# Dense rows read by head group, masks of the second scores as selects on GpSimd, and another order on VectorE, in an attention and routed-experts kernel

## The chip, the cores and the metric

The kernel runs on one core of a Trainium2 chip. A core has TensorE (matmul, written PE in the profile, its weight loads PEld), VectorE (DVE), ScalarE (ACT), GpSimd (POOL) and SyncE (SP, which here only issues DMAs), and sixteen DMA engines that they share. The metric is the device time of one execution in microseconds, the median of several runs. Lower is better.

## What is computed

One transformer block on 32 sequences of 256 rows of 128 numbers. First causal attention with 16 heads of 8 numbers and a position bias with a slope per head, then a routed feed-forward stage with 8 experts of which each row takes two:

```python
Q = (x @ W_Q.T).reshape(b, s, H, HD).transpose(0, 2, 1, 3)      # K, V likewise; x is normalised
attn = jnp.einsum('bhqd,bhkd->bhqk', Q, K) / jnp.sqrt(jnp.float32(HD))
slopes = 1.0 / (2.0 ** 8) ** ((jnp.arange(H, dtype=jnp.float32) + 1) / H)
rel = jnp.minimum(pos[None, :] - pos[:, None], 0).astype(jnp.float32)
bias = slopes[:, None, None] * rel[None, :, :]
attn = jnp.where(causal[None, None], attn + bias[None], -jnp.inf)
attn = jax.nn.softmax(attn, axis=-1)
out = jnp.einsum('bhqk,bhkd->bhqd', attn, V)                    # then out @ W_O.T, added to x
# feed-forward: xn = rms-normalised layernorm of x; top 2 of 8 experts per row
vals, idx = jax.lax.top_k(xn @ Wg + bg, K)
y = jax.nn.silu(a) * b @ W2_e + b2_e                            # a, b = xf @ W1a_e + b1a_e, xf @ W1b_e + b1b_e
```

## The kernel before

The program has two parts. Part A is attention and routing, batch by batch; part B reads the routed rows expert by expert. The change touches part A alone.

**Pipeline.** Part A is software-pipelined. `iteration(i, h)` runs for i from -3 to 35 and for two halves h = 0, 1; iterations 6 to 25 are a hardware loop over an even and an odd one (a pair). Each engine has its own `iteration` (SP from L381, GpSimd L467, ScalarE L486, VectorE L715, TensorE L902), runs its list strictly in order, and is tied to the others by semaphores. A batch has 16 heads in four groups of four; half 0 handles the heads 0 to 7 of batch i, half 1 the heads 8 to 15.

**Scores twice.** Scores are made by matmuls with the four heads of a group side by side. The *first scores* (`for_max`, rows `qd` as weights, `km` as moving data, 512 columns, queries on partitions) only give each query's maximum: VectorE's `maxima` (L580) reduces them. The maxima are split in a high and a low part (`split_maxima`), transposed on TensorE (L946), copied by ScalarE to `maxT` and put by a DMA into rows of `qm` (L402). The *second scores* (`for_exp`, weights `kd`, moving data `qm`, keys on partitions) then come out with the maximum already subtracted, and ScalarE exponentiates them into `pk0`, `pk1` (L496). Each set comes in three steps u = 0, 1, 2 of two banks b: u = 0 is the diagonal block of the later keys (512 columns for four heads), u = 1 and 2 are two groups whose diagonal blocks are 256 columns a bank. Six PSUM banks serve both sets in turn.

**Masks.** Ahead of every score matmul a matmul of the identity with a table of 0 and -1e30 (`mask`, L820 for u = 0 with 512 columns, L823 for the others with 256) starts the accumulation in the bank, so that what lies in the future is -1e30.

**Weighing.** `weigh_values` (L862, L865) multiplies the exponentials of the half before with the values, c = 0 for four heads and c = 1 for the next four. It stands behind `for_max(0)` of the next half and waits for the exponentials. ScalarE copies the result to `oT`, TensorE transposes it (L1011, at the end of a half), and VectorE's `weighted_values` (L598, L600) divides by the sum of the exponentials into `on`. The transposes of the maxima at L946 wait for `on`, since both use the same bank.

**Rows in memory.** The score operands are laid out through an image in device memory: projected rows are split in `hi` and `lo` (ScalarE L516, VectorE L566), written by three DMAs (`write_roles`, L375 to L379), and read back as 96 rows of roles and heads. `read_masked` (L359) reads `km` or `qm` with four DMAs, one for each head group of 24 rows, in two runs of 2 KB a row, into a buffer in which all other heads stay zero. `read_dense` (L350) reads `qd` or `kd` with one DMA over the four groups, 4 KB a row. SP's order in a half is: the reads, then the maxima's row, and in half 0 the image writes of the batch after next. `qm` and `kd` are read in half 0, `km` and `qd` in half 1 for the batch whose first scores begin at the next iteration.

**Routing.** After attention each pair of batches gives four tiles of rows. VectorE computes their statistics; GpSimd turns variances into a scale (`scale_group`, L442 to L450, seven operations in a chain, half 1 of odd iterations); VectorE writes scaled rows to `xrows` (`scaled_rows`, L642 to L647, half 1 of even ones), TensorE transposes them (L874) and multiplies with the router's weights (L880). VectorE picks two experts in twelve small steps in half 0 of the odd iteration, and its half 1 computes slots (`places_of_rows`). GpSimd then sends the rows with eight indirect DMAs (`send_rows`, L459), four at the end of the odd iteration and four at the start of the even one. `xrows` may be overwritten when all eight have landed (semaphore `scattered`).

## Time and profile before

| | us |
|---|---|
| median of 3 runs | 1171.35 |
| lowest and highest | 1166.96, 1172.6 |
| the profiled execution | 1182.27 |
| its span, first to last instruction | 1180.4 |

| engine | busy us in the span | share |
|---|---|---|
| TensorE, matmul | 962.4 | 82% |
| TensorE, weight load | 727.3 | 62% |
| VectorE | 732.5 | 62% |
| ScalarE | 506.6 | 43% |
| GpSimd | 359.7 | 30% |

The busy times are of the whole program. A stretch is better read by a view of its own: a window gives busy times, the clock that TensorE was granted (1.00 is 2.4 GHz, 0.50 is 1.2 GHz), and the mean share of the sixteen DMA engines in use; a list of waits says which engine stood idle until whose instruction; a timeline gives starts and lengths in order. The profile is of one execution, which took 11 us more than the median.

### The profile page before, as it was taken

How to read it: one execution, taken by the hardware profiler on the slowest of the kernel's cores; microseconds unless marked ns; L12 is line 12 of the kernel's file. 1: busy time of each engine (PE TensorE's matmuls, PEld its weight loads, DVE VectorE, ACT ScalarE, POOL GpSimd, SP SyncE). 2: the span in 40 equal slices, each digit the busy share in tenths (PEclk: the TensorE clock that was granted, in tenths of full speed). 3: DMA queues.
4: the chain of work that ended last, by engine and by line, in shares of the span. 5: the costliest groups of instructions: out<-in, count | busy, mean ns of one | idle time of the engine just before them, and what ended most of it. 6: DMA issues, size and time to landing. Idle time of an engine off the chain costs nothing. (4 is left out here: it accounts for less than half of the span.)

```text
span 1180.4 us, 25451 instructions
## 1 busy us (share of the span) xinstructions
PE 962.4 (82%) x7236; PEld 727.3 (62%) x7237; DVE 732.5 (62%) x2005; ACT 506.6 (43%) x958; POOL 359.7 (30%) x467
## 2 busy tenths in 40 slices
PE   1388898988898989889889883299999999999940
PEld 0255565655665656556656552288888888888830
DVE  3355586866777677668757564265665656566638
ACT  0044454544454444445435450244444444444425
POOL 3000113421442243134213235224444333334430
PEclk9688999999999999989989895599999999999975
DMA  5544434434443443334354340621111112111139
GB/s 133 159 141 137 138 129 129 146 113 142 136 135 123 137 137 134 114 127 139 119 186 136 118 165 31 209 56 55 55 56 56 55 55 62 56 54 54 37 106 347
DMA packets 96995, 136.28 MB, mean 115 GB/s; under 512 B 12453, under 2 KB 67109, under 8 KB 96613
## 3 DMA queue, kind: packets, MB, share of 16 engines
q1 hardware_dynamic: 87864, 116.87, 31.4%
q0 software_dynamic: 9088, 18.89, 4.7%
q8 instruction: 21, 0.34, 0.1%
q14 instruction: 22, 0.17, 0.0%
HBM read 86.43 MB, written 52.72 MB: 118 GB/s over the span
## 5 line engine op out<-in xcount | busy, mean ns | idle before, releaser
L580 DVE TENSOR_REDUCE negmax<-sc 128x2 f32<-128x512 f32 (+1 forms) x384 | 246.8, 685 | 149.6 <-PE sc L852 144.7
L496 ACT ACTIVATE pk<-sc 128x512 f32<-128x512 f32 x384 | 209.0, 600 | 73.3 <-PE sc L852 70.0
L1290 PE MATMUL ab_ps<-xhl,w_now 128*128 128x512 f32 x936 | 235.4, 401 | 3.2 <-DVE w_now L1249 2.7
L1153 POOL DMA_INDIRECT expert_outputs<-ys,result_now x156 | 149.3, 957 | 245.8 <-DVE ys L1255 208.2
L852 PE MATMUL sc<-km,qd 128*128 128x512 f32 x384 | 147.8, 467 | 69.8 <-DMA qd<-roles 69.8
L1290 PEld LDWEIGHTS ab_ps<-xhl,w_now 128*128 128x128 f32 x936 | 170.8, 189 | 36.9 <-DVE w_now L1249 4.0
L1181 ACT ACTIVATE sa<-ab_ps,bias_now 128x512 f32<-128x512 f32 x156 | 107.5, 689 | 191.2 <-PE ab_ps L1290 188.3
L1226 DVE SCALAR_TENSOR_TENSOR hT<-ab_ps,bias_now,sa 128x512 f32<-128x512 f32 x156 | 117.0, 750 | 99.9 <-ACT sa L1181 79.9
L1311 PEld LDWEIGHTS y_psb<-w,hT 128*128 128x128 f32 x1248 | 145.3, 192 | 4.7 <-issue 1.4
L852 PE MATMUL sc<-qm,kd 128*128 128x512 f32 x384 | 146.6, 463 | 0.0
L1311 PE MATMUL y_psb<-w,hT 128*128 x1248 | 145.7, 275 | 1.0 <-DVE hT L1226 1.0
L423 POOL TENSOR_SCALAR var_eps<-mean_var 128x2 f32<-128x2 f32 x32 | 6.1, 190 | 417.7 <-DVE mean_var L551 417.7
L502 ACT COPY oT<-x 128x512 f32<-128x512 f32 x64 | 37.5, 586 | 208.2 <-PE x L865 208.2
L459 POOL DMA_INDIRECT expert_inputs<-xrows,slot_now x112 | 109.2, 975 | 41.5 <-issue 41.5
L852 PEld LDWEIGHTS sc<-km,qd 128*128 128x128 f32 x384 | 63.6, 198 | 87.4 <-DMA qd<-roles 80.1
L823 PE MATMUL sc<-cb 128*128 128x256 bf16 x512 | 99.1, 275 | 0.0
L862 PE MATMUL x<-pk,va 128*32 128x256 f32 x1024 | 90.4, 429 | 0.0
L820 PE MATMUL sc<-cb 128*128 128x512 bf16 x256 | 80.8, 399 | 0.0
L852 PEld LDWEIGHTS sc<-qm,kd 128*128 128x128 f32 x384 | 65.2, 197 | 12.5 <-issue 2.2
L823 PEld LDWEIGHTS sc<-cb 128*128 128x128 bf16 x512 | 45.1, 99 | 19.7 <-issue 15.4
L865 PE MATMUL x<-pk,va 128*32 128x128 f32 x1024 | 56.4, 295 | 0.0
L1255 DVE TENSOR_TENSOR ys<-y_psb,b 128x512 f32<-128x512 f32 x39 | 27.0, 692 | 44.4 <-PE y_psb L1311 44.4
(131 smaller groups left out, 1171.7 us busy)
## 6 DMA issues: line engine op xcount, KB each, us to landing
roles<-hi SPq DMA_DIRECT2D x64, 256.0 KB
km<-roles SPq DMA_DIRECT2D x128, 96.0 KB
qd<-roles SPq DMA_DIRECT2D x32, 384.0 KB
qm<-roles SPq DMA_DIRECT2D x128, 96.0 KB
kd<-roles SPq DMA_DIRECT2D x32, 384.0 KB
xg<-expert_inputs SPq DMA_DIRECT2D x39, 264.0 KB, 2.9
roles<-lo SPq DMA_DIRECT2D x32, 256.0 KB
yg<-expert_outputs SPq DMA_DIRECT2D x32, 256.0 KB, 4.2
```

The source lines that it names most:

```text
L459: nc.gpsimd.indirect_dma_start(xs_dram, bass.IndirectOffsetOnAxis(slots[:, choice, t:t + 1], 0), rows[:, t, choice, :], None).then_inc(sca ...
L496: nc.scalar.activation(out.rearrange("p g q -> p (g q)"), bank2(u, b), ACT.Exp).then_inc(exp_ready, 1)
L580: reduce(dst, src, AX.X, ALU.max, negate=True).then_inc(max_ready, 1)
L820: nc.tensor.matmul(bank, ident_bf, pattern, start=True, stop=False, skip_group_check=True)
L823: nc.tensor.matmul(diag, ident_bf, pattern[:, 0:2 * P], start=True, stop=False, skip_group_check=True)
L852: nc.tensor.matmul(bank_of(u, b), dense[:, par, 2 * p + (b if u == 0 else u - 1), block], moving, start=False, stop=True, skip_group_check ...
L862: nc.tensor.matmul(X[1][32 * head:32 * head + 32, c * S:(c + 1) * S], va[:, par, 0, first_head + head, :], pk0[:, p, c, head, :], start=Tr ...
L1153: nc.gpsimd.indirect_dma_start(ys_dram, bass.IndirectOffsetOnAxis(result_now[:, 1 - s, t:t + 1], 0), ys[:, 1 - s, t, :], None).then_inc(y_ ...
L1181: nc.scalar.activation(sa[:, c % 2, :], ab_ps[c % 2][0][:, :], ACT.Silu, bias=bias_now[:, s, c:c + 1]).then_inc(silu_ready, 1)
L1226: stt(hT[:, s, c, :], ab_ps[c % 2][1][:, :], bias_now[:, s, FC + c:FC + c + 1], sa[:, c % 2, :], ALU.add, ALU.mult).then_inc(h_ready, 1)
L1290: last_i = nc.tensor.matmul(ab_ps[c % 2][ab][:, :], w1_now[:, s, wpart, ab, c * P:(c + 1) * P], xhl[:, s, xpart, :], start=m == 0, stop=m ...
L1311: last_i = nc.tensor.matmul(y_psb[o][:, t * D:(t + 1) * D], hT[:, o, c, t * P:(t + 1) * P], w2[:, bass.ds(e[0] * F + c * D, D)], start=c = ...
```

## The change

**Dense rows.** `qd` and `kd` become one buffer `dense`, ordered by parity, head half, queries or keys, and group. `read_dense` now issues one DMA for each head group, 24 rows in two runs of 2 KB, into it. The semaphores count eight DMAs instead of five for each read.

**Masks.** `masks_for_exp` keeps its waits but masks only where `masked_at` holds: the group of heads 0 to 3 (half 0, u = 0 bank 0 and both banks of u = 1), whose slopes are steepest. For the other twelve heads the score matmul starts the accumulation itself, and GpSimd's new `clear_future` sets the exponentials of the future to zero in place (affine selects). TensorE waits for semaphore `cleared` in `weigh_values`, but for the first four heads.

**GpSimd.** `scale_group` is one pow instead of seven operations; VectorE's copy of the variance (L630) becomes a multiply-add that prepares it. The eight indirect DMAs are sent as 1, 4, 1 and 2, between the selects.

**VectorE.** `weighted_values` comes first in each half, `scaled_rows` comes ahead of the second maxima, and the doubling of the rows stays where it was, as `rows_twice`.

```diff
             lo = sba("lo", [P, 2, S], fp32r)
-            qd = sba("qd", [P, 2, NC, S], fp32r)
-            kd = sba("kd", [P, 2, NC, S], fp32r)
+            dense = sba("dense", [P, 2, 2, 2, 2, S], fp32r)
...
-                def read_dense(buf, first_block, par, placed):
-
-                    sp.dma_start(buf[0:ROLES, par, :, :].rearrange("r c s -> r (c s)").bitcast(fp32),
-                                 image[par, first_block:first_block + 3, :, :].rearrange("b (r g) x -> g (b r) x", g=NG)
-                                 ).then_inc(placed, 16)
+                def read_dense(w, par, placed):
+
+                    for g in range(NG):
+                        first = g * ROLES // NG
+                        sp.dma_start(dense[first:first + ROLES // NG, par, :, w, :, :].rearrange("r p c s -> r p (c s)").bitcast(fp32),
+                                     rows_of(w, par)[g]).then_inc(placed, 16)
...
+                def clear_future(i, h, u):
+
+                    for b in range(2):
+                        if h == 0 and 0 == (b if u == 0 else u - 1):
+                            continue
+                        pool.wait_ge(exp_ready, 6 * (2 * i + h) + 2 * u + b + 1)
+                        pool.sem_inc(turn_p, 1)
+                        pk = pk1[:, h, b, :, :] if u == 0 else pk0[:, h, u - 1, 2 * b:2 * b + 2, 0:P]
+                        nc.gpsimd.affine_select(pk, pk, [[0, NG if u == 0 else 2], [1, P]], ALU.is_ge, 0.0, base=0,
+                                                channel_multiplier=-1).then_inc(cleared, 1)
...
                 def iteration(i, h, even):
+                    if within(i - 1 + h):
+                        clear_future(i - 1 + h, 1 - h, 2)
+                    if h == 0 and even and (not isinstance(i, int) or 6 <= i):
+                        send_rows(i - 1, 1, 4)
+                    if h == 1 and even and (not isinstance(i, int) or 6 <= i):
+                        send_rows(i - 1, 6, 2)
+                    if within(i):
+                        clear_future(i, h, 0)
+                        clear_future(i, h, 1)
...
                     if h == 1 and sends_at(i, even):
-                        send_rows(i, 0)
+                        send_rows(i, 0, 1)
...
                     if h == 0 and even and (not isinstance(i, int) or 6 <= i):
-                        send_rows(i - 1, 1)
+                        send_rows(i - 1, 5, 1)
...
-                    pick(0)
-                    if within(i + 1):
-                        maxima(g, 0)
-                    pick(1)
                     if h == 0 and within(i - 2):
                         weighted_values(i - 1, 1)
                     if h == 1 and within(i - 1):
                         weighted_values(i, 0)
-                    pick(2)
+                    pick(0)
+                    if within(i + 1):
+                        maxima(g, 0)
+                    pick(1, 2)
...
+                def masked_at(h, u, b):
+
+                    return h == 0 and 0 == (b if u == 0 else u - 1)
...
-                        mask(bank2(u, b), causalT, u, 0)
+                        if masked_at(h, u, b):
+                            mask(bank2(u, b), causalT, u, 0)
...
+                def weigh_values(n, g, p, par, c):
                     pe.wait_ge(exp_ready, 6 * g + 4 + 2 * c)
+                    if p == 0 and c == 1:
+                        pe.wait_ge(cleared, 9 * n + 3)
+                    if p == 1:
+                        pe.wait_ge(cleared, 9 * n + (9 if c else 7))
```

**Order on TensorE.** From the weighing of the second four heads in half 1 of an even iteration on, in the straight-line iterations behind the loop, which have the loop's order. `sc` is the score banks, `cb` the mask table, `pk` the exponentials. Before:

```order
L862 MATMUL x<-pk,va 32x256 x4
L865 MATMUL x<-pk,va 32x128 x4
L820 MATMUL sc<-cb 128x512 x2
L852 MATMUL sc<-qm,kd 128x512 x2
L946 MATMUL x<-cf,parts 16x128 x2
L823 MATMUL sc<-cb 128x2x128 x2
L852 MATMUL sc<-km,qd 128x512 x2
L823 MATMUL sc<-cb 128x2x128 x2
L852 MATMUL sc<-qm,kd 128x512 x2
L899 MATMUL x<-wv,xnT 128x128 x2
L823 MATMUL sc<-cb 128x2x128 x2
```

After:

```order
L884 MATMUL x<-pk,va 32x256 x4
L887 MATMUL x<-pk,va 32x128 x4
L869 MATMUL sc<-qm,dense 128x512 x2
L968 MATMUL x<-cf,parts 16x128 x2
L835 MATMUL sc<-cb 128x2x128 x2
L869 MATMUL sc<-km,dense 128x512 x2
L869 MATMUL sc<-qm,dense 128x512 x2
L921 MATMUL x<-wv,xnT 128x128 x2
L835 MATMUL sc<-cb 128x2x128 x2
L869 MATMUL sc<-km,dense 128x512 x2
```

The masks ahead of both second scores (`qm`) are gone; those ahead of the first scores (`km`) stay.

**Order on GpSimd.** From the start of an even iteration. Before:

```order
L459 DMA expert_inputs<-xrows,slot_now 73216x132 x4
L423 TENSOR_SCALAR var_eps<-mean_var 128x2
L426 TENSOR_TENSOR rstd<-var_eps,cf 128x2
L423 TENSOR_SCALAR var_eps<-mean_var 128x2
L426 TENSOR_TENSOR rstd<-var_eps,cf 128x2
L442 TENSOR_SCALAR dev<-var_now 128x4
L443 TENSOR_TENSOR dev<-dev,cf 128x4
L444 TENSOR_TENSOR dev<-dev 128x4
L445 TENSOR_TENSOR dev<-dev,var_now 128x4
L447 TENSOR_SCALAR dev<-dev 128x4
L448 TENSOR_TENSOR dev<-dev,cf 128x4
L450 TENSOR_TENSOR scale<-dev 128x4
```

After:

```order
L458 AFFINE_SELECT pk<-pk 128x2x128 x2
L446 DMA expert_inputs<-xrows,slot_now 73216x132 x4
L458 AFFINE_SELECT pk<-pk 128x512
L446 DMA expert_inputs<-xrows,slot_now 73216x132
L458 AFFINE_SELECT pk<-pk 128x2x128 x2
L446 DMA expert_inputs<-xrows,slot_now 73216x132 x2
L458 AFFINE_SELECT pk<-pk 128x512 x2
L458 AFFINE_SELECT pk<-pk 128x2x128 x2
L425 TENSOR_SCALAR var_eps<-mean_var 128x2
L428 TENSOR_TENSOR rstd<-var_eps,cf 128x2
L458 AFFINE_SELECT pk<-pk 128x2x128 x2
L458 AFFINE_SELECT pk<-pk 128x512
```

Eight sends with nothing between become four, one and two between selects, with the last one, or first, at the end of the odd iteration. Each select stands behind the exponential that it clears.

**Order on VectorE.** Half 1 of an even iteration. Before:

```order
L580 TENSOR_REDUCE negmax<-sc 128x4 x2
L598 RECIPROCAL rden<-x 128x16
L600 TENSOR_TENSOR on<-x,rden 128x128
L625 COPY mv_all<-mv 128x4
L630 COPY var_now<-mv 128x2
L547 BN_STATS stats<-xs 128x6 x2
L551 BN_AGGR mean_var<-stats 128x2 x2
L580 TENSOR_REDUCE negmax<-sc 128x2 x2
L642 TENSOR_SCALAR xrows<-xs,mv_all,scale 128x128 x4
L645 COPY xrows<-result_row 128x8
L647 COPY xrows<-xrows 128x4x128
L580 TENSOR_REDUCE negmax<-sc 128x2 x2
```

After:

```order
L604 RECIPROCAL rden<-x 128x16
L606 TENSOR_TENSOR on<-x,rden 128x128
L586 TENSOR_REDUCE negmax<-sc 128x4 x2
L631 COPY mv_all<-mv 128x4
L636 TENSOR_SCALAR var_now<-mv 128x2
L553 BN_STATS stats<-xs 128x6 x2
L557 BN_AGGR mean_var<-stats 128x2 x2
L649 TENSOR_SCALAR xrows<-xs,mv_all,scale 128x128 x4
L586 TENSOR_REDUCE negmax<-sc 128x2 x2
L656 COPY xrows<-result_row 128x8
L658 COPY xrows<-xrows 128x4x128
L586 TENSOR_REDUCE negmax<-sc 128x2 x2
```

`rden` and `on` stand ahead of the first maxima, and the four scaled rows ahead of the second ones.

## Rows read from the trace of the kernel before

**Rows 1.** The page's busy times: engine, busy us, share of the span, instructions.

```profile
span 1180.4 us, 25451 instructions
PE 962.4 (82%) x7236; PEld 727.3 (62%) x7237; DVE 732.5 (62%) x2005; ACT 506.6 (43%) x958; POOL 359.7 (30%) x467
```

**Rows 2.** Windows, eight pairs of iterations: length, busy us by engine, clock, DMA share, GB/s.

```profile
240.34:566.68 326.34, 288.72 (x2448) 194.72 (x2448) 232.69 (x752) 157.05 (x328) 100.58 (x152) 0.96 0.40 131
```

**Rows 3.** Waits in those eight pairs: who waited for whom, total us, times, longest.

```profile
PE sc L852 <- DMA qd<-roles: 22.4, 8, 3.7
DVE negmax L580 <- PE sc L852: 56.0, 32, 4.9
PE x L946 <- DVE on L600: 9.8, 8, 1.2
PE x L874 <- DVE xrows L642: 2.7, 8, 0.4
DVE mv L620 <- DVE stats L614: 2.8, 16, 0.2
DVE mean_var L551 <- DVE stats L547: 2.4, 16, 0.2
```

**Rows 4.** Timeline of TensorE at an odd start: start us, us, what [idle before <-releaser].

```profile
318.74 0.59 PE L820 MATMUL sc<-cb 128*128 128x512 bf16 x2
321.35 0.73 PE L852 MATMUL sc<-km,qd 128*128 128x512 f32 x2 [2.02 <-DMA qd<-roles]
```

**Rows 5.** Timeline of SP's DMA issues: start us, us from first to last issue, count.

```profile
307.01 0.40 SPq L375 DMA_DIRECT2D roles<-hi  x1
312.41 1.56 SPq L359 DMA_DIRECT2D km<-roles  x4
314.02 0.66 SPq L350 DMA_DIRECT2D qd<-roles  x1
```

**Rows 6.** Windows of three short stretches, columns as in rows 2.

```profile
314.00:315.00 1.00, 1.00 (x10) 0.89 (x9) 1.00 (x3) 0.71 (x2) 0.66 (x1) 1.00 0.70 209
316.00:317.50 1.50, 1.50 (x12) 1.22 (x12) 1.50 (x3) 0.79 (x3) 0.00 (x0) 1.00 0.28 87
324.00:325.50 1.50, 1.50 (x4) 0.83 (x4) 0.61 (x3) 0.69 (x2) 0.00 (x0) 0.50 0.26 106
```

**Rows 7.** Timeline of TensorE: masks (L820, L823), scores (L852) and what follows.

```profile
303.14 0.61 PE L820 MATMUL sc<-cb 128*128 128x512 bf16 x2
303.39 0.82 PE L852 MATMUL sc<-qm,kd 128*128 128x512 f32 x2
304.05 0.38 PE L946 MATMUL x<-cf,parts 128*16 128x128 f32 x2
304.27 0.38 PE L823 MATMUL sc<-cb 128*128 128x256 bf16 x2
304.40 0.71 PE L852 MATMUL sc<-km,qd 128*128 128x512 f32 x2
304.95 0.59 PE L814 MATMUL x<-xnT,wq 128*128 128x256 f32 x2
```

**Rows 8.** GpSimd's groups over the whole run: busy us, mean ns, idle before.

```profile
L476 POOL MEMSET qm<- 128x8192 f32 x1 | 6.9, 6924 | 0.3 <-POOLq L1381 0.3
L448 POOL TENSOR_TENSOR dev<-dev,cf 128x4 f32<-128x4 f32 x16 | 16.1, 1006 | 2.7 <-POOL dev L447 0.5
```

**Rows 9.** Timelines of ScalarE, TensorE and GpSimd where an even batch's second half begins.

```profile
308.90 1.09 ACT L496 ACTIVATE pk<-sc 128x512 f32<-128x512 f32 x2 [0.96 <-PE sc L852]
...
311.04 0.61 PE L862 MATMUL x<-pk,va 128*32 128x256 f32 x8
...
311.36 0.96 POOL L459 DMA_INDIRECT expert_inputs<-xrows,slot_now  x1 [0.30 <-issue]
```

**Rows 10.** Timeline of VectorE in the second half of an even iteration.

```profile
313.59 1.29 DVE L580 TENSOR_REDUCE negmax<-sc 128x2 f32<-128x512 f32 x2
314.80 1.11 DVE L642 TENSOR_SCALAR xrows<-xs,mv_all,scale 128x128 f32 x4
```

89 lines of the change are left out of this document (40 added, 49 removed).

## The prediction

> **What bounds the kernel now.** I read the page's busy shares first [rows 1]: TensorE is busy for 82% of the span, VectorE for 62%, so TensorE or what it waits for sets the time of most stretches. The page's slices show two parts, attention with routing up to about 705 us and the experts behind it. The change touches only the first. There the work repeats every two batches (an even and an odd iteration), so I took eight such pairs together: 326.34 us [rows 2], that is 40.8 us a pair, with VectorE busy for 232.69 / 8 = 29.1 us of each and a mean clock of 0.96.
>
> Then the waits of those eight pairs [rows 3]. TensorE waits 22.4 us (2.8 a pair, once in each) for the dense rows `qd`, 9.8 us (1.2 a pair) for the weighted values `on`, and 2.7 us (0.34 a pair) for the scaled rows. VectorE waits 56.0 us for scores. It also waits for its own results, in small pieces, of which 2.8 + 2.4 us stand in the rows; with the shorter ones I put that at 1.5 us a pair, so VectorE's own floor is about 29.1 + 1.5 = 30.6 us.
>
> The wait for `qd` costs twice. Its matmul could run when its masks had, from 319.3, and starts at 321.35 [rows 4]; a stretch behind it is granted 0.50 of the clock, the 1.2 GHz level [rows 6], after TensorE had stood idle. The mean of 0.96 [rows 2] means that 0.04 x 40.8 = 1.6 us of full-speed time a pair are lost to that. So one late transfer costs 2.8 + 1.6 = 4.4 us a pair.
>
> **Why it is late** is the step on which most rests. The four masked reads are issued from 312.41 and the dense one at 314.02 [rows 5], and the rows land at about 321.2, 8.8 us after the first issue. While masked reads run, the DMA engines are 0.70 busy and move 209 GB/s; behind them, with only a dense read left, 0.28 and 87 GB/s, and in the next half, where only the dense read of the other kind is under way, 0.26 and 106 GB/s [rows 6]. 0.26 of sixteen engines is four of them: the dense read, whose outermost dimension is the four head groups, is carried by four engines, while a masked read of 24 rows keeps about eleven or twelve busy. Its 384 KB take 384 / 104 = 3.7 us at that rate and stand on engines that have masked packets too.
>
> **The change, part by part.**
>
> *Dense reads in four pieces.* Each piece has the form of a masked read. At 209 GB/s the 384 KB take 1.9 us, not 3.7. The price is issue time on SP: four masked reads take 1.56 us, one dense read 0.66 [rows 5], so eight of one form take 3.1 us, 0.9 more, twice in an iteration. The data flow beside the issues, so the last landing is the first issue + 3.1 us + about 2 us for the last piece, 5.1 us against 8.8 now. TensorE needs it, after its own gain below, about 1 us earlier than now, 6 us after the first issue at 312.41. The image writes begin at 307.01 [rows 5], and the tail of the earlier dense read no longer lies beside them. I take the whole wait as gone: -2.8 and -1.6 us a pair. Bounds: it could keep 1.0 us (landing 1.5 us later than reckoned), or start no earlier at all (the first rival). Of what SP does behind the longer issues, the maxima's row (one DMA) is the first to be late; it is used half an iteration on, so 0.9 us of delay are covered by that distance.
>
> *Masks that go.* Of the masks of second scores, one of 512 columns and two of 256 go in the first half of a batch and two and four in the second, so 6144 columns a pair. From the start of a group with two masks of 512 to the next work is 0.91 us, of one with masks of 256 it is 0.68 [rows 7]: 0.23 us for 512 columns, so 12 x 0.23 = 2.8 us a pair at most. At least it is what lies between the start of two masks and that of their scores, 0.25 us for 512 columns each [rows 7], so 6144 / 1024 x 0.25 = 1.5 us. I take 2.3, nearer to the first, because the weight loads of two scores in a row have only each other to hide behind. All of it lies on TensorE's path.
>
> *Selects on GpSimd in their place.* Eighteen a pair, six of 512 elements and twelve of 256. No row shows a select. From below, the nearest row is the memset, 6.92 us for 8192 elements, 0.85 ns each: 0.22 and 0.43 us. From above, the pow of four elements in 1.01 us [rows 8] shows that a slow operation costs a microsecond before elements count; twice the memset's rate with 0.2 us of fixed cost gives 0.63 and 1.07 us. I take 0.45 and 0.7, so 12 x 0.45 + 6 x 0.7 = 9.6 us a pair. GpSimd loses five short operations and one pow in exchange (about 2 us) and stands idle for two thirds of a pair now. What counts is the last select before the weighing matmuls. Exponentials end at 309.99 and the second four heads are weighed from 311.04 [rows 9]: 1.05 us between. Two selects of 0.45 us of which the first runs beside the second exponential end 0.5 us after it, so nothing is added. A select of 256 elements costs nothing up to about 0.8 us. The Trainium skill (GPSIMD Engine Reference, section 3.1) gives about 2.6 cycles an element for two-input work; an estimate from it is 0.55 us for 256 elements. No run here shows it, and the sum would be the same by it.
>
> *Weighted values first on VectorE, scaled rows earlier.* The 1.2 us that TensorE waits for `on` are there because a maximum of 1.29 us [rows 10] runs first. But VectorE has 30.6 us of work in a pair that shrinks to some 34, and the odd batch has the twelve steps of picking, so it arrives late there whatever it begins with. I give 0.3 of the 1.2 us as gained.
>
> *The scatters.* Eight indirect DMAs a pair, 1.26 us apart. Now they end at 312.32 [rows 9]. After the change five are issued in the first half, and two wait behind selects that wait for the last exponentials (309.99, about 0.4 us earlier then): 309.6 + 0.5 + 2 x 1.26 = 312.6. The scaled rows overwrite what is sent, and they now stand ahead of the second maximum, at about 313.5 instead of 314.80 [rows 10]. With about 1.3 us from the issue's end to landing that is 313.9, so VectorE waits 0.4 us and the second maximum comes 0.4 + 1.15 us later. The second scores behind it then wait. I count +0.9 us a pair for both (bounds 0 and 2).
>
> Sum for a pair: 40.8 - 4.4 - 2.3 - 0.3 + 0.9 = 34.7 us. TensorE's own floor is 40.8 less all waits (2.8 + 1.6 + 1.2 + 0.3) less 2.3 of masks, 32.6, and VectorE's 30.6 + 0.4 = 31, so 34.7 leaves 2.1 us a pair in which one of two nearly full engines waits for the other. There are 16 pairs: 16 x 6.1 = 98 us. At the start, where batches wait for one read after another, some 3 us more. The profiled execution takes 1182.3 us (span 1180.4), 11 us over the median of 1171.35, and I lower the median by what the profile gives: 1171 - 101 = 1070.
>
> **The rivals.**
>
> *The dense reads land no earlier.* If the low DMA rate is the rate of the memory rows and not of four engines, four pieces take as long and are issued 0.9 us later. Then the wait and its clock stay, and only the masks come off, in part eaten by TensorE's earlier arrival: about -1.5 us a pair, 1147 us. Against it: the same share of 0.26 at two places with other traffic and without [rows 6].
>
> *Selects of over 0.8 us for 256 elements.* At 1.2 us two of them end 1.9 us after the second exponential, 0.8 too late in each of four halves, and VectorE's slack takes none of it: 34.7 + 3.2 = 37.9, 1117 us.
>
> *GpSimd and VectorE slow each other.* The change puts 9.6 us of streaming from on-chip memory on GpSimd beside VectorE. If what VectorE does from there and not from the scores (about a third of 29.1 us) took a tenth more, a pair would take 1 us more: 1086 us. The Trainium skill (GPSIMD Engine Reference, section 8) names such contention for VectorE's two-input work and its two-port modes. No row here has both.
>
> *The engines fit better.* If the 2.1 us in which they wait for each other shrink to 0.6, a pair takes 33.2: 1046 us.
>
> *Slower than before.* The selects again, at a price from which they decide. The gain of 6.1 us a pair is 1.5 a half; it is used up when the second select ends 1.05 + 1.5 = 2.6 us after the exponential, so when one of 256 elements takes over 1.6 us (6 ns an element). At 2.0 us the time is 1171 + 16 x 4 x 0.8 = 1222. For it: no row shows a select, and 1.01 us for four elements shows how slow this engine can be. Against it: that is a pow, and the memset runs at 0.85 ns.
>
> **How the numbers follow.** Likeliest case 0.60 (1050 to 1095), dense reads no earlier 0.10, slow selects 0.10, contention 0.08, better fit 0.07, slower than before 0.05. Predicted: 1070. The range of 1040 to 1125 takes in all but the dense reads that don't change, the slower case and edges of the others. A measurement of this kernel tells some 0.5% (6 us) from no change. Faster by more 0.94, within 0.01, slower 0.05.
>
> **What the profile after would show.** TensorE's wait for dense rows under 3 us in eight pairs; no stretches of 106 GB/s at 0.26; a clock of 0.99 or 1.00 in the loop; pairs of 33.5 to 36 us; selects under 0.8 us for 256 elements with no wait of the weighing matmuls for GpSimd; VectorE over 80% busy in the loop, with a short wait ahead of the scaled rows for the scatters. A pair above 37 us, or a clock still at 0.96, makes the prediction wrong; so does a wait for `cleared` that is the longest of TensorE's.

## The result, and the profile after

| | us | ratio to before, 95% interval |
|---|---|---|
| before, median of 4 runs beside it | 1169.15 | |
| changed kernel, median of 4 runs | 1153.64 (1151.57 to 1154.92) | 0.987 (0.9824 to 0.9917) |
| forecast | 1070, range 1040 to 1125 | |

The change makes the kernel 1.3% faster. I had forecast 8.5%, and the time lies outside the range. The profiled execution took 1151.57 us (span 1149.8), 2 us under its median. That of before is 13 us over the median beside it, so the two traces lie 30.6 us apart where the medians lie 15.5, and part of the difference between the two traces below belongs to that one execution of before.

The page of the changed kernel, its busy times and one of its costliest groups (columns as in rows 1 and, for the group, count, busy us, mean ns, idle before):

```profile
span 1149.8 us, 25647 instructions
PE 942.1 (82%) x6886; PEld 723.2 (63%) x6949; DVE 748.9 (65%) x2005; ACT 500.4 (44%) x958; POOL 465.2 (40%) x659
...
L869 PE MATMUL sc<-km,dense 128*128 128x512 f32 x384 | 152.2, 479 | 19.7 <-DMA dense<-roles 19.7
```

The wait for dense rows is 19.7 us in the whole run, where the page before shows 69.8. The selects are there, 288 of them. TensorE's share of the span is 82% as before [rows 1], which says nothing of what it waits for now. Seven pairs of the loop, the window that answers to rows 2:

```profile
248.64:529.81 281.17, 245.34 (x1988) 169.92 (x2016) 209.78 (x659) 134.26 (x287) 134.12 (x217) 0.93 0.44 133
```

That is 281.17 / 7 = 40.2 us a pair. It was 40.8, and I had forecast 34.7. VectorE is busy for 209.78 / 7 = 30.0 us of a pair (29.1 before), and the mean clock is 0.93, lower than the 0.96 of [rows 2]. The waits of the same seven pairs, which answer to rows 3:

```profile
DVE xrows L649 <- DMA expert_inputs<-xrows,slot_now: 18.1, 7, 3.2
...
PE x L896 <- DVE xrows L649: 16.1, 7, 2.9
...
PE x L884 <- POOL pk L458: 7.3, 7, 1.1
...
PE x L968 <- DVE on L606: 4.5, 7, 0.6
...
PE sc L869 <- DVE negmax L586: 2.2, 7, 0.3
```

TensorE's wait for dense rows, 2.8 us a pair in [rows 3], is not in the list. Instead VectorE waits 18.1 / 7 = 2.6 us a pair for the scatters to land, and TensorE 2.3 us for the scaled rows behind them. It waits 7.3 / 7 = 1.0 us a pair for selects and 0.6 for the weighted values (1.2 in [rows 3]).

The time can be placed by the transposes of the scaled rows on TensorE, one in a pair. The timeline before, for the first of all and for two in the loop, eight pairs apart:

```profile
155.24 0.63 PE L874 MATMUL x<-cf,xrows 128*128 128x128 f32 x4 [0.43 <-DVE xrows L642]
...
275.08 0.66 PE L874 MATMUL x<-cf,xrows 128*128 128x128 f32 x4 [0.33 <-DVE xrows L642]
...
605.09 1.09 PE L874 MATMUL x<-cf,xrows 128*128 128x128 f32 x4 [5.46 <-DVE xrows L642]
```

and the same ones after:

```profile
130.56 0.63 PE L896 MATMUL x<-cf,xrows 128*128 128x128 f32 x4 [0.68 <-DVE xrows L649]
...
248.64 0.66 PE L896 MATMUL x<-cf,xrows 128*128 128x128 f32 x4 [2.10 <-DVE xrows L649]
...
573.76 1.09 PE L896 MATMUL x<-cf,xrows 128*128 128x128 f32 x4 [5.65 <-DVE xrows L649]
```

The changed kernel is 24.7 us ahead at the first (155.24 - 130.56), where no scatter has been sent yet, 26.4 us at the second (275.08 - 248.64), and 31.3 us at the last (605.09 - 573.76). So of the 30.6 us by which the two spans differ, 24.7 are won while the pipeline fills, and 4.9 in the eight pairs between the last two, 0.6 us each. If 5 of the 13 us by which the trace of before is over its median lie in these pairs, they gained nothing. The loop is where the forecast gain of 98 us went. In the start, up to those first transposes, TensorE waits 35.1 us for dense rows before and 19.1 us after.

One pair of the loop, from the timelines of GpSimd, SP, VectorE and TensorE of the changed kernel:

```profile
321.69 1.56 SPq L361 DMA_DIRECT2D km<-roles  x4
...
322.70 0.96 POOL L446 DMA_INDIRECT expert_inputs<-xrows,slot_now  x1 [0.31 <-issue]
...
323.30 1.62 SPq L354 DMA_DIRECT2D dense<-roles  x4
...
327.56 1.12 DVE L649 TENSOR_SCALAR xrows<-xs,mv_all,scale 128x128 f32 x4 [3.21 <-DMA expert_inputs<-xrows,slot_now]
...
328.73 0.66 PE L896 MATMUL x<-cf,xrows 128*128 128x128 f32 x4 [2.91 <-DVE xrows L649]
```

The last of the eight scatters is issued until 323.66. The reads for the next first scores are issued from 321.69 to 324.9, across it. VectorE is done with its statistics at 324.35 and begins the scaled rows at 327.56, 3.9 us after the last scatter's issue. TensorE, which had its scores by 325.8, stands for 2.91 us. Behind such a stall the clock falls, as it did behind the dense rows': after the one that ends at 287.37 it is at its lower level (window, columns as in rows 2):

```profile
289.00:295.00 6.00, 5.78 (x33) 4.27 (x37) 3.99 (x12) 1.09 (x3) 0.84 (x2) 0.50 0.46 128
```

And one timeline of GpSimd and TensorE for the second new wait, at the start of an even iteration:

```profile
311.38 1.06 POOL L446 DMA_INDIRECT expert_inputs<-xrows,slot_now  x1 [0.18 <-issue]
312.46 0.77 POOL L458 TENSOR_SCALAR_AFFINE_SELECT pk<-pk 128x256 f32<-128x256 f32 x2
...
313.29 0.64 PE L884 MATMUL x<-pk,va 128*32 128x256 f32 x8 [1.12 <-POOL pk L458]
```

The first scatter of the eight begins at 311.38, since its slots are ready. The selects for the exponentials of the half before stand behind it in GpSimd's list and end at 313.23, and the weighing matmuls wait 1.12 us for them.

### The profile page after: what moved, and what is told of

Read it like the earlier page. It is cut to its first block and busy times, and to the rows that moved or that the text cites. A ratio compares the mean times of both kernels' runs of the same rounds, so it can differ in the third digit from the quotient of the medians.

```text
span 1149.8 us, 25647 instructions
## 1 busy us (share of the span) xinstructions
PE 942.1 (82%) x6886; PEld 723.2 (63%) x6949; DVE 748.9 (65%) x2005; ACT 500.4 (44%) x958; POOL 465.2 (40%) x659
## 5 line engine op out<-in xcount | busy, mean ns | idle before, releaser
L458 POOL TENSOR_SCALAR_AFFINE_SELECT pk<-pk 128x256 f32<-128x256 f32 (+1 forms) x288 | 137.2, 485 | 311.4 <-ACT pk L502 303.2
L869 PE MATMUL sc<-km,dense 128*128 128x512 f32 x384 | 152.2, 479 | 19.7 <-DMA dense<-roles 19.7
L869 PE MATMUL sc<-qm,dense 128*128 128x512 f32 x384 | 140.2, 447 | 5.3 <-DVE negmax L586 4.8
L508 ACT COPY oT<-x 128x512 f32<-128x512 f32 x64 | 37.5, 586 | 197.2 <-PE x L887 197.2
L869 PEld LDWEIGHTS sc<-km,dense 128*128 128x128 f32 x384 | 66.7, 203 | 35.1 <-DMA dense<-roles 23.7
L869 PEld LDWEIGHTS sc<-qm,dense 128*128 128x128 f32 x384 | 65.5, 194 | 22.4 <-DVE negmax L586 9.9
L835 PE MATMUL sc<-cb 128*128 128x256 bf16 x320 | 61.5, 274 | 0.0
L884 PEld LDWEIGHTS x<-pk,va 128*32 128x32 f32 x1024 | 26.2, 117 | 47.2 <-issue 33.1
L1271 DVE SCALAR_TENSOR_TENSOR w_now<-w,ln_w,w_now 128x1024 fp32r<-128x1024 f32 x39 | 49.9, 1280 | 6.2 <-ACT w_now L1193 6.2
```

Source lines behind the costliest of these rows:

```text
L458: nc.gpsimd.affine_select(pk, pk, [[0, NG if u == 0 else 2], [1, P]], ALU.is_ge, 0.0, base=0, channel_multiplier=-1).then_inc(cleared, 1)
L835: nc.tensor.matmul(diag, ident_bf, pattern[:, 0:2 * P], start=True, stop=False, skip_group_check=True)
L869: nc.tensor.matmul(bank_of(u, b), dense[:, par, p, w, b if u == 0 else u - 1, block], moving, start=w == KEYS and not masked_at(p, u, b), ...
L884: nc.tensor.matmul(X[1][32 * head:32 * head + 32, c * S:(c + 1) * S], va[:, par, 0, first_head + head, :], pk0[:, p, c, head, :], start=Tr ...
```

## The experiments

The times of before differ by some us between the chips of these runs (medians 1169 to 1179), so kernels are compared by their ratio to the runs of before beside them.

| run | what it is | us | ratio (95%) |
|---|---|---|---|
| | changed kernel | 1153.6 | 0.987 (0.982 to 0.992) |
| e1 | reads alone | 1118.9 | 0.954 (0.948 to 0.959) |
| e2 | masks as selects alone | 1176.9 | 1.003 (1.000 to 1.007) |
| e3 | VectorE's order alone | 1159.3 | 0.989 (0.983 to 0.995) |
| e4 | changed, last scatters earlier | 1115.7 | 0.952 (0.946 to 0.958) |
| e5 | reads and order | 1156.1 | 0.979 (0.972 to 0.986) |
| e6 | masks and order | 1185.4 | 1.006 (1.003 to 1.009) |
| e7 | changed, two buffers, two scatters a half | 1102.3 | 0.934 (0.930 to 0.939) |
| e8 | as e7, masks on TensorE | 1105.0 | 0.937 (0.932 to 0.942) |
| e9 | changed, scaled rows late | 1150.6 | 0.977 (0.974 to 0.981) |
| e10 | reads, weighted values first | 1127.5 | 0.958 (0.954 to 0.962) |
| e11 | as e7, no loop | 1082.5 | 0.918 (0.914 to 0.922) |
| e12 | as e8, no loop | 1079.4 | 0.918 (0.914 to 0.922) |
| e13 | changed, no loop | 1145.6 | 0.974 (0.968 to 0.981) |
| e14 | as e13, two buffers alone | 1101.6 | 0.935 (0.928 to 0.942) |

**Theory A.** The scatters' landing, through the one buffer of scaled rows, became the chain that sets the pair. **Rivals**: the reads in four pieces only move the crowding (B); the selects slow VectorE until it is the bound (C); both engines are full and any wait that goes comes back elsewhere (D).

**e1, the reads alone.** The kernel before with `read_dense` and the layout of the change, nothing else:

```diff
-                    sp.dma_start(buf[0:ROLES, par, :, :].rearrange("r c s -> r (c s)").bitcast(fp32),
+                    for g in range(NG):
+                        sp.dma_start(dense[first:first + ROLES // NG, par, :, w, :, :]...,
+                                     rows_of(w, par)[g]).then_inc(placed, 16)
```

> The kernel before with the dense reads in four pieces and nothing else. Theory A (the late landing of the scatters is what took the gain of the change): here all eight scatters are sent before the read of the first scores begins, the scaled rows stand where they stood, so TensorE's wait for dense rows goes (22 us in eight pairs before, under 5 expected), the clock in the loop rises to 0.99 or 1.00, and a pair takes 36.5 to 37.5 us instead of 40.8: 1100 to 1115 us. Rival B (twelve engines instead of four only move the crowding, so that other transfers wait for the dense reads): TensorE or VectorE waits as long for scatters or image writes as it did for dense rows: 1155 to 1170 us.

It took 1118.9 us, three times the change's gain and more. Its window of 300 us in the loop, and TensorE's two largest waits there:

```profile
240.00:540.00 300.00, 282.09 (x2516) 195.27 (x2516) 239.34 (x766) 161.26 (x338) 106.47 (x159) 1.00 0.49 147
```

```profile
PE x L950 <- DVE on L603: 9.8, 8, 1.2
PE x L878 <- DVE xrows L645: 4.8, 8, 1.0
```

The clock is 1.00, no wait for dense rows stands in the list of this window, and the pairs take 36.4 to 36.6 us (transposes at 255.15, 291.66, 328.07). The prediction's term for the reads gives 40.8 - 4.4 = 36.4. That the two agree to the tenth is in part chance, since the 40.8 come from an execution over the median. B falls. So does the thought that the scatters must hold a pair up as soon as the dense rows' stall is gone: here it is gone, and VectorE waits for scatters once in eight pairs, 0.6 us. The Trainium skill (DMA: Bandwidth & Descriptors, section "Why a DMA increments its semaphore by 16 and not by 1") says that a DMA is spread over the largest number up to sixteen that divides the outermost dimension of both sides: four for the old dense read and twelve for 24 rows. By that rule the shares are 0.25 and 0.75, and the trace agrees, with 0.26 behind and 0.70 beside masked reads [rows 6].

**e2 and e3, the other parts alone.** e2 is the kernel before with all GpSimd, mask and semaphore edits of the change; e3 with VectorE's order alone:

```diff
+                    if h == 1 and picks_at(i, even):
+                        scaled_rows(i)
                     if h == 0 and within(i + 3):
                         normalise(i + 3)
...
-                        scaled_rows(i)
+                        rows_twice(i)
```

> The kernel before with the masks of twelve heads as selects, GpSimd's one pow and the scatters sent 1, 4, 1, 2, but dense reads in one piece and VectorE's old order. Theory A: the masks take 2.3 us a pair off TensorE, the selects add 1.0 us of waiting at the start of an even iteration as in the changed kernel, the wait for dense rows stays at 2.8 us and grows by what TensorE is earlier: 1150 to 1170 us, with the scaled rows late by 1 us or more, since the last two scatters run beside the reads. Rival C (the selects slow VectorE's reads of memory): VectorE is busy over 1 us a pair longer than the 29.1 us of before, and the time is over 1170 us.

> The kernel before with VectorE's new order alone: weighted values first, scaled rows ahead of the second maxima. Theory A: the scatters end as before, at about the place where the scaled rows now stand, and land over a microsecond later, so VectorE waits 0.5 to 2 us a pair for them. TensorE's wait for the weighted values falls from 1.2 us to 0.6 or less. What is won or lost is in part taken by the wait for dense rows that follows: 1160 to 1180 us. If the order alone were good for the change's gain of 15 us, 1155 us.

e2 gave 1.003 (1.000 to 1.007), no gain although the masks of twelve heads are gone, and its 1176.9 us lie above the 1150 to 1170 that I expected. That is the time of rival C, but not its condition: VectorE is busy 219.14 us in 300, 29.0 us a pair of 39.7, no more than before. In its window of 300 us TensorE waits for the weighted values (17.8 us), the scaled rows (9.5), dense rows (6.6) and selects (4.1). e3 gave 0.989, a gain of the size of the whole change (1159.3 us, just under the expected 1160 to 1180), with VectorE waiting 13.6 us in eight pairs for scatters, as expected. Its window and another of its waits show more:

```profile
240.00:540.00 300.00, 280.52 (x2490) 191.12 (x2489) 233.76 (x760) 157.84 (x330) 100.57 (x152) 1.00 0.44 143
```

```profile
PE sc L857 <- DMA qd<-roles: 7.3, 12, 1.2
```

With the dense read still in one piece, TensorE's wait for it is 0.9 us a pair instead of 2.8, the clock is 1.00 and a pair takes 37.1 us. So most of that wait goes by VectorE's order alone too. The read is no faster: it is issued from 305.54 and its scores start at 314.46, 8.9 us later, as before.

**e4, the last two scatters earlier.** One thing moved in the changed kernel:

```diff
-                    if h == 1 and even and (not isinstance(i, int) or 6 <= i):
-                        send_rows(i - 1, 6, 2)
...
-                        send_rows(i - 1, 5, 1)
+                        send_rows(i - 1, 5, 3)
```

> The changed kernel with one thing moved: the last two of the eight scatters are sent in the first half of the even iteration, behind the one before them, not behind the selects of the second half. Theory A: they are sent some 1.3 us earlier and most of their data moves before the read for the next first scores begins. VectorE's wait for them falls from 2.6 us a pair to under 0.8, TensorE's for the scaled rows from 2.3 to under 1, the clock rises to 0.98 or more, and in exchange the last selects of the first half are 0.8 to 1.0 us late. A pair goes from 40.2 to 36.5 to 37.5 us: 1095 to 1115 us. Rival D (VectorE and TensorE are both full, the wait for scatters is slack that would go anywhere): the wait goes and another comes in its place, 1145 to 1155 us.

1115.7 us, 0.952. Its waits and its window in the loop:

```profile
PE x L882 <- POOL pk L458: 23.8, 17, 1.8
...
DVE xrows L647 <- DMA expert_inputs<-xrows,slot_now: 8.2, 8, 1.1
```

```profile
240.00:540.00 300.00, 266.60 (x2334) 184.15 (x2335) 246.92 (x761) 155.92 (x334) 157.41 (x254) 0.99 0.50 150
```

VectorE's wait for scatters is 1.0 us a pair, TensorE's for scaled rows is gone, the clock is 0.99 and a pair takes 36.8 us (between transposes at 245.70 and 282.48). Two scatters of eight stand half an iteration earlier, and the ratio goes from 0.987 to 0.952, some 40 us: D falls as the account of the whole miss. What it costs in exchange is larger than expected, 23.8 us for selects in the eight pairs (3 us a pair), because they now stand behind two more scatters at the middle of the even iteration.

**e5, e9 and e10, the place of the scaled rows.** e5 joins e1 and e3. e9 is the changed kernel with `scaled_rows` back behind the second maxima. e10 is e1 with `weighted_values` first and the scaled rows in their old place:

```diff
-                    pick(0)
-                    if within(i + 1):
-                        maxima(g, 0)
-                    pick(1)
                     if h == 0 and within(i - 2):
                         weighted_values(i - 1, 1)
...
+                    pick(0)
+                    if within(i + 1):
+                        maxima(g, 0)
+                    pick(1, 2)
```

> Dense reads in four pieces and VectorE's new order together, masks on TensorE and the scatters as before, eight in a row. The reads alone gave 1118.9 us with 36.45 us a pair, of which TensorE waits 1.2 for the weighted values and 0.6 for scaled rows. Theory A: the first of these goes, the scatters end before the next read is issued and cost VectorE under 1.5 us a pair: 35.2 to 36.2 us a pair, 1095 to 1115 us. So the change without its selects and without its scatter order would be some 45 us faster than with them. Rival E (the parts get in each other's way without the selects too): 1118 us or more.

> The changed kernel with the scaled rows back behind the second maxima of the half, everything else as changed. It tells what the early place costs by itself. Theory A, made sharper by the runs with reads and order together (1156 us) against the reads alone (1119 us): the scatters land 3 to 4 us after the last is issued wherever they are, and the early place turns that into idle time of VectorE. Here one maximum of 1.3 us and the slots' place lie in between, so the wait falls from 2.6 us to about 1.3 and the second maximum is no longer behind it, but TensorE still waits for the scaled rows about 2 us: 1140 to 1152 us. If the place is all that counts: 1120 us or less.

> The reads in four pieces and the weighted values first on VectorE, the scaled rows where they were, masks on TensorE, scatters eight in a row. Theory A: it keeps the 36.45 us a pair of the reads alone and takes the wait for weighted values (1.2 us a pair) down to under 0.7; no wait for scatters over 0.5 us a pair. 35.4 to 36.2 us a pair, 1103 to 1117 us. If the two parts of VectorE's order are equally bad, it is 1135 us or more.

e5 missed. I had expected 1095 to 1115, and two parts that gain 4.6% and 1.1% alone gain 2.1% together. Its waits in 300 us of the loop:

```profile
DVE xrows L645 <- DMA expert_inputs<-xrows,slot_now: 28.3, 8, 4.0
PE x L883 <- DVE xrows L645: 21.0, 8, 3.1
```

VectorE waits 3.5 us a pair for scatters, though all eight are sent in a row as before and no select stands anywhere. e10 missed by less (1127.5 us, expected 1103 to 1117), and in the same way: the weighted values' wait went, and the pair became longer than in e1, 37.5 us. Timelines of SP, GpSimd and VectorE in it:

```profile
284.73 1.55 SPq L362 DMA_DIRECT2D km<-roles  x4
...
286.46 0.95 POOL L462 DMA_INDIRECT expert_inputs<-xrows,slot_now  x1 [0.30 <-issue]
...
291.08 1.11 DVE L645 TENSOR_SCALAR xrows<-xs,mv_all,scale 128x128 f32 x4 [2.37 <-DMA expert_inputs<-xrows,slot_now]
```

The last scatter's issue ends at 287.41, 2.7 us after the read began, and the scaled rows start 3.7 us later. So this is a chain of its own: slots, eight scatters at 1.27 us, landing, scaled rows. In e1, with the same reads and sends, the masked read begins 1.4 us before the last issue's end, and the scaled rows start 2.5 to 3.1 us after it, mostly without a wait. What e10 has beside e1 is the weighted values first, and every kernel here that has them first and one buffer waits for the scatters, e3 with the late dense rows too.

e10 also shows that a stall alone need not bring the clock down. One stall of TensorE, and the window behind it:

```profile
292.25 0.66 PE L877 MATMUL x<-cf,xrows 128*128 128x128 f32 x4 [2.79 <-DVE xrows L645]
```

```profile
292.25:299.00 6.75, 6.75 (x67) 5.01 (x68) 5.12 (x18) 3.12 (x7) 0.00 (x0) 1.00 0.38 116
```

It stands 2.8 us here and 21.1 us in eight pairs, and the clock stays at 1.00, with 0.99 as the mean of 300 us. Of seven such stalls in the loop, six are followed by eight or nine us at 1.00, and one by a mean of 0.85. In the changed kernel a lower mean, 0.62 to 0.82, follows each of nine stalls of 2.0 to 2.9 us. What makes the difference was not tried.

e9 gave 0.977 against 0.987, 1150.6 us as expected: the late place saves 1%, VectorE's wait for scatters falls to 11.4 us in eight pairs (1.4 each), and TensorE still waits 18.4 us in 300 for the scaled rows. Place alone is not the cause.

**e6, masks and order without the reads.**

> The changed kernel with its dense reads in one piece again. It tells whether the crowding behind which the scatters land is that of twelve engines. Theory A: the two late scatters then run beside masked reads and a dense read on four engines, land as late on those (3 us or more after the last issue), and the wait for dense rows comes back beside it: 1155 to 1180 us, a pair of 40 us or more. Rival F (only the reads in four pieces crowd the scatters out): VectorE's wait for scatters falls from 2.6 us a pair to under 1, and the time is 1140 to 1155 us.

1.006, or 1185.4 us, above the expected 1155 to 1180. In 300 us VectorE waits 14.6 us for scatters and TensorE 10.2 for dense rows. The scaled rows start 2.3 to 3.2 us after the last scatter's issue here, 3.0 to 3.9 in the changed kernel and 3.1 to 3.9 in e5. The reads in four pieces may add up to about a microsecond, but without them the landing takes over 2 us as well, so that the pieces make the landing long (F) falls as the main cause.

The traces show what the landing goes with. In e2 the masked read begins in some pairs only behind the last scatter (GpSimd, SP and VectorE):

```profile
316.60 0.96 POOL L443 DMA_INDIRECT expert_inputs<-xrows,slot_now  x1 [0.30 <-issue]
...
318.00 1.56 SPq L358 DMA_DIRECT2D km<-roles  x4
...
319.48 1.53 DVE L646 TENSOR_SCALAR xrows<-xs,mv_all,scale 128x128 f32 x4
```

There the scaled rows start 1.9 us after the issue's end without a wait. In e3 they wait, and start 2.2 us after it where the read began 0.7 us before the issue's end, and 3.3 us where it began 1.7 us before. In the changed kernel the read begins 2.0 us before (3.0 to 3.9 us), in e5 and e10 2.7 us before (3.1 to 3.9 us). The order is not strict (e13 has 2.3 us once at 2.1), and no run moves the read alone, so that it is the cause stays an argument.

**e7 and e8, two buffers.** Scaled rows and slots get two buffers, used in turn by pairs, and the body of the loop four iterations. Two scatters stand in each half, behind the selects of u = 2:

```diff
-            xrows = sba("xrows", [P, RT, 2, ROW], fp32)
+            xrows2 = [sba(f"xrows{m}", [P, RT, 2, ROW], fp32) for m in range(2)]
...
-                with eng.Fori(STEADY, NB - 6, 2) as i:
+                with eng.Fori(STEADY, NB - 9, 4) as i:
...
+                    if even and (not isinstance(i, int) or 6 <= i):
+                        send_rows(i - 1, 2 * h, 2, back=1)
+                    if not even and (not isinstance(i, int) or 7 <= i):
+                        send_rows(i - 2, 4 + 2 * h, 2, back=2)
```

e8 is the same with all masks on TensorE and no selects.

> The changed kernel with two buffers for the scaled rows and the slots, used in turn by pairs (the loop body is four iterations), and two scatters in each half, always behind the last selects. Nothing waits for a scatter then, and no select stands behind one that began just before. Theory A: waits for scatters 0, for selects under 0.3 us a pair, clock 0.99 or 1.00; a pair is TensorE's 33 us of work plus about 1 us of turns: 33.5 to 35 us, 1060 to 1085 us. Rival C (VectorE, slowed by the selects, is the bound): VectorE over 93% busy in the loop, 35 to 37 us a pair, 1085 to 1110 us.

> As the run with two buffers, but all masks stay on TensorE and there are no selects. It measures what the selects are worth when nothing else is in the way. Theory A: 2.0 to 2.6 us a pair more than with selects, 35.5 to 36.5 us a pair, 1095 to 1110 us. Rival C (what the selects take from VectorE gives the gain back): within 0.5 us a pair of the run with selects, and VectorE's copies and casts are back at the lengths of before (0.16 us for the copy of mean and variance, 0.20 us for the cast of the maxima).

Two pairs of e7 that follow each other, and the first of them in e8 (windows):

```profile
247.19:281.62 34.43, 32.39 (x289) 22.59 (x289) 29.62 (x95) 19.30 (x41) 19.39 (x32) 1.00 0.49 148
281.62:322.23 40.61, 34.94 (x289) 24.28 (x289) 29.57 (x95) 19.41 (x41) 19.23 (x31) 0.92 0.46 138
```

```profile
247.28:281.77 34.49, 34.02 (x307) 23.88 (x306) 29.09 (x95) 19.51 (x42) 10.77 (x14) 1.00 0.49 149
```

A pair of 34.43 us at a clock of 1.00, where I had forecast 34.7 for the change. The next one takes 40.61, and the timeline of VectorE shows why:

```profile
307.95 0.26 DVE L608 RECIPROCAL rden<-x 128x16 f32<-128x16 f32 x1 [4.46 <-issue]
```

It idles 4.46 us for nothing that the profile names, at the turn of the loop. That is a cost of this body of four iterations, and e7 (1102.3 us, expected 1060 to 1085) missed its range mostly by it: without a loop (e11) the same code takes 1082.5 us. e8 is the surprise, though its 1105.0 us lie in the range of theory A: TensorE does 1.6 us more in its pair (34.02 us busy against 32.39) and the pair takes 34.49, 0.06 us more. VectorE is busy 29.09 us in it and 29.62 with the selects. TensorE's waits in the first window of e7:

```profile
PE x L901 <- DVE xrows L653: 1.1, 2, 0.7
...
PE x L973 <- DVE on L610: 0.6, 1, 0.6
...
PE sc L874 <- DVE negmax L590: 0.3, 1, 0.3
```

and the only one that it has in that of e8:

```profile
PE x L1014 <- ACT va L533: 0.2, 1, 0.2
```

So with the selects TensorE stands 1.1 us for scaled rows, 0.6 for weighted values and 0.3 for maxima, together 2.0 us for work of VectorE, and without them for none. Rival C named the outcome, but not its condition: VectorE is 86% busy in e7's pair, not over 93%. No wait for a DMA is in either list.

**e11 and e12, the same without a loop.**

```diff
-                for i in range(FIRST, STEADY):
-                    step(i)
-                with eng.Fori(STEADY, NB - 9, 4) as i:
...
-                for i in range(NB - 6, LAST):
+                for i in range(FIRST, LAST):
                     step(i)
```

> The kernel with two buffers for scaled rows and with selects, but written out from the first iteration to the last, without a loop. In the looped one each turn of the loop costs VectorE 4.5 us of idle time in which it waits for nothing that the profile names, and the pair that holds the turn takes 39 to 40.6 us instead of 34.4. Theory A: the straight code has no such pair: 34.4 to 35 us everywhere, 1102 - 5 x 5.5 = 1070 to 1082 us. If code that is not repeated is fetched as slowly as a loop's start, it is 1100 us or more.

> The same without selects, all masks on TensorE. In the looped pair of kernels the selects were worth 0.2 us a pair at most (34.43 against 34.49 us), since VectorE was the fuller engine in both. Theory C: again within 0.5% of the straight kernel with selects, 1072 to 1087 us. Theory A in its first form (the masks are worth 2.3 us a pair once nothing else waits): 35 us slower than with selects.

1082.5 and 1079.4 us, both 0.918. They are the fastest kernels of this study, 8% below before and 7% below the changed kernel. Selects or masks make no difference that can be measured. The expectation's reason, that VectorE is the fuller engine in both, does not hold: it is busy 29.6 us in e7's pair, and TensorE 32.4.

**e13 and e14, the buffering alone.** e13 is the changed kernel without a loop, e14 the same with the two buffers and the scatters where the change has them.

> The changed kernel written out from the first iteration to the last, nothing else altered: the ground against which the next run is read. Its loop of two iterations showed no idle turn, only the pair at the loop's end does, so it is within 10 us of the changed kernel: 1143 to 1160 us, VectorE waiting 2 to 3 us a pair for scatters.

> The same straight code with two buffers for scaled rows and slots, used in turn, and the scatters sent 1, 4, 1, 2 at the places of the change. It takes away the wait for scatters and leaves every other part of the change as it is. Theory A: that wait, the wait of TensorE behind it and the clock it costs are 2.3 + 0.3 + 2.4 = 5.0 us of a pair of 40.2, the wait for a select behind a scatter (1.0 us a pair) stays: about 35.4 us a pair, 70 to 80 us below the straight changed kernel, 1070 to 1095 us. Rival G (the order of sends costs as much as the wait): above 1110 us.

The buffering alone takes 44 us off, ratio 0.935 against 0.974. The pair falls from some 39.3 us to 35.6. I had expected 70 to 80 us from it, and 1101.6 us is above the expected range. In 300 us of e13 VectorE stands ahead of the scaled rows for this, with no releaser named:

```profile
DVE xrows L642 <- issue: 17.8, 8, 2.9
```

At 2.2 us a pair it has about the size and the place of the changed kernel's wait for scatters, and it is gone in e14, where the scaled rows start 0.6 us after a scatter's issue. These are TensorE's largest waits in 300 us of e14:

```profile
PE x L885 <- POOL pk L458: 7.9, 8, 1.2
PE x L897 <- DVE xrows L649: 5.7, 8, 1.0
```

They are the select behind a scatter (1.0 us a pair, as in the changed kernel) and 0.7 us for scaled rows whose inputs are all there. Sending the scatters two in each half, behind the selects, as in e11 is worth the rest, 35.6 to 34.5 us. So the wait for the buffer is the larger part, 0.039 of the 0.056 between the ratios of e13 and e11, and the place of the scatters the smaller.

## Why the prediction was wrong

**The dense reads: right in the loop.** Term -2.8 and -1.6 us. The wait is gone from the loop, and alone (e1) the pair fell to 36.45 us where the term gives 36.4. That the four engines alone made the rows late was too narrow: in e3 the read is as slow, and most of the wait is gone.

**The scatters: the step that failed.** I wrote "about 1.3 us from the issue's end to landing", "VectorE waits 0.4 us", and +0.9 us a pair with bounds 0 and 2. The landing took 3.0 to 3.9 us and VectorE waited 2.6. My 1.3 us had no row behind it: in the trace before, the scaled rows came 2.5 us after the last issue [rows 9, 10] and did not wait, so all that it could show was "2.5 us or less". The bound of the landing should have been 2.5 from above at the least, and the wait, at a place 1.3 us earlier, up to 1.6. Even that falls short of the 2.6 measured, because the landing grew beyond 2.5 us, with the reads under way. Taken for TensorE, 2.3 us for the scaled rows and 0.3 for the second maxima behind them stand where I had 0.9.

**The clock: not followed through.** I priced what 2 us of standing cost in clock before, and took it as gone. In the changed kernel stalls of 2.0 to 2.9 us are followed by the lower level again: 0.07 x 40.2 = 2.8 us a pair, against the 1.6 of before. Why it is more was not tried; in a pair of the changed kernel stand the stall, the wait for selects and that for maxima, where before there was mainly one. In e10, with stalls as long, the clock was 0.99 in the mean, so a stall of this length does not by itself have that price.

**The selects: duration right, place wrong.** 411 and 634 ns measured (forecast 0.45 and 0.7 us; the estimate of 0.55 us for 256 elements, from a figure for two inputs, was too high for this operation of one input):

```profile
L458 POOL TENSOR_SCALAR_AFFINE_SELECT pk<-pk 128x256 f32<-128x256 f32 x90 | 36.6, 411 | 68.9 <-ACT pk L502 65.7
L458 POOL TENSOR_SCALAR_AFFINE_SELECT pk<-pk 128x512 f32<-128x512 f32 x44 | 27.2, 634 | 65.5 <-ACT pk L502 64.6
```

"so nothing is added" held at the middle of an iteration, which was the place that I worked out. At the start of an even one the first scatter stands ahead of the selects, in the order on GpSimd that was shown ahead of the prediction, and TensorE waits 1.0 us a pair.

These three add up to the measured pair: 34.7 + (2.3 + 0.3 - 0.9) + 2.8 + 1.0 = 40.2. The agreement is no proof, because it leaves the terms for masks and weighted values as forecast, and both were off, as follows.

**The masks: 1.6 us and not 2.3, and not on the path.** Without them TensorE is busy 1.6 us less in a pair (e7 against e8), near the lower bound of 1.5. "All of it lies on TensorE's path" is refuted by e7 and e8, and again by e11 and e12. In a pair in which nothing waits for DMAs, 1.6 us of TensorE's busy time more or less change the pair by 0.06: with the masks TensorE is busy 34.02 us of 34.49 and waits 0.2 us, and with the selects it is busy 32.39 and waits 2.0 us for VectorE. My reading is that both engines' chains end at the same height there, so that what leaves TensorE is waited for at once; the runs show the two lists of waits and the two times, and no run lightens VectorE alone. I had let the masks' 2.3 us through to the sum in full. That the sum for the undisturbed pair came out right (34.7 against 34.43) is then partly luck: e8 comes to 34.49 with all its masks, and what it lacks beside e1 are waits for VectorE, 1.2 us for weighted values and 0.6 for scaled rows, where the sum had 0.3.

**Contention, a rival: real, its share of the miss not shown.** The same two instructions of VectorE in the loop before,

```profile
L587 DVE CAST parts<-negmax 128x16 fp32r<-128x16 f32 x29 | 5.9, 202 | 0.7
...
L625 DVE COPY mv_all<-mv 128x4 f32 x14 | 2.2, 159 | 0.0
```

and after, with the maxima, which read the score banks:

```profile
L586 DVE TENSOR_REDUCE negmax<-sc 128x2 f32<-128x512 f32 x118 | 75.6, 682 | 14.4 <-PE sc L869 12.8 <-DVE slot_now L712 1.6
L593 DVE CAST parts<-negmax 128x16 fp32r<-128x16 f32 x30 | 9.7, 324 | 0.8
...
L631 DVE COPY mv_all<-mv 128x4 f32 x15 | 4.5, 298 | 0.0
```

The cast goes from 202 to 324 ns and the copy from 159 to 298, while the maxima stay (685 to 682 ns). e11 and e12 differ only in selects or masks: there the copy takes 481 ns with them and 159 without, the scaling of a tile of rows 540 and 343, and the cast 257 and 247. So the selects stretch the first two, and the cast's stretch in the changed kernel is not theirs by themselves. In sum VectorE is busy 0.5 us a pair more in e7 than in e8, 0.9 more in the changed kernel than before, and 1.2 more in e11 than in e12 (259.62 and 248.94 us in 300). What it costs in time stays open: the two kernels without selects are not faster than those with them by anything that can be measured. The Trainium skill (GPSIMD Engine Reference, section 8) says that VectorE's work in a two-port mode or with two inputs from on-chip memory shares its interface with GpSimd. The copy and the scaling of rows, which read one input from on-chip memory, fit this if they run in such a mode, which no run here shows.

**The weighted values: forecast too small.** I gave 0.3 of 1.2 us; TensorE's wait for them fell by 0.6, twice that.

**The start: far too small.** I put "some 3 us more" there, and the changed kernel was 24.7 us ahead at the first transposes of scaled rows. e1 is 14.7 us ahead there (140.52), and in the start TensorE's wait for dense rows falls by 16 us and the mean clock rises from 0.88 to 0.97 in the changed kernel. This error has the other sign. It is luck that it hid part of the loop's: of the 98 us forecast for the pairs, the traces show some 6.

**The other rivals.** Dense reads that land no earlier, slow selects, and slower than before all fell. (By its own sum, 3.2 us a pair more, slow selects would have been 1121 us and not 1117.) The case that came, a new wait of the size of the old one in the chain of the scatters, was not among them. Its mechanism stood in the text, as a term.

## What to carry to other kernels

When a stall goes and an order changes at once, price every chain anew that meets its reader earlier, and the two together. Here the reads alone took the stall off and the scatters were hardly waited for, 0.6 us in eight pairs (e1); with VectorE's new order they cost VectorE 3.5 us a pair (e5). Where a trace shows that something was ready in time but not when, its duration has only an upper bound, and a step that moves its reader earlier must be priced with that bound. Here the buffer that is written again in each period was worth doubling: the two buffers alone gave 44 us, moving two scatters (e4) some 40. And before work is taken off the engine that is busiest by the page, look at what its neighbour can deliver: with 1.6 us taken off, TensorE waited 2.0 us for VectorE (e7 against e8).

## What the runs showed of the hardware

A scatter of 128 rows of 528 bytes let its rows be overwritten 2.2 to 3.9 us after GpSimd's issue ended when reads had begun 0.6 us or more before that (e3 2.2 at the least, the changed kernel 3.9 at the most), and within 1.9 us when they began behind it (e2). Selects on GpSimd stretch two kinds of VectorE's short instructions on on-chip memory, a copy from 159 to 481 ns and the scaling of rows from 343 to 540 ns (e12 and e11), but not reductions from the score banks (682 ns in both). A loop body of four iterations costs VectorE 3.8 us (e8) to 4.3 us (e7) of idle time at a turn in the mean, where a body of two shows 0.2 us (changed kernel). TensorE's clock fell to 0.50 behind stalls of 2.0 to 2.9 us in the changed kernel, and stayed at 1.00 behind six of seven in e10, one of 2.8 us among them.
